# Two graph layers with mixtures of experts: x3 of layer 0 read from PSUM once with a ScalarE share, a shorter reciprocal root, and layer 1's first norms in side steps

### What does this kernel compute?

```python
# layer 0, graph part
h = n1 @ W.T + b                        # n1 = layernorm(x)
hp = leaky_relu(adj @ h, 0.2)
g = sigmoid(concat(n1, hp) @ gate_w.T + gate_b)
x3 = x + g * n1 + (1 - g) * hp
# layer 1, graph part
hp = prelu(adj @ (n1 @ W.T + b), alpha)
x3 = x + hp
# both layers, expert part: 8 experts, 2 per token, hidden size 256 and 512
z = layernorm(layernorm(x3))            # layer 0; layer 1 has gains per expert
w, e = softmax of the top 2 of the router's logits
x = x3 + sum_k w_k * (gelu(z @ W1[e_k] + b1[e_k]) @ W2[e_k] + b2[e_k])
```

### What was edited?

In layer 0, x3 = x + g n1 + (1 - g) hp was made from `dif` = n1 - hp and `x + hp`, each read from PSUM, and a third pass. Since x = n1 * std + mean, ScalarE now makes `dif` = n1 * ka + mean with ka = std + g, which equals x + g n1 (`blend`), and VectorE makes x3 = (1 - g) hp + dif in one pass that reads hp from PSUM. For that, hp's three groups have three PSUM banks instead of two, and both halves of n1's transpose share one bank. The group 0 of `hp_rows` moves to the end of the batch's own aggregation, the halves of the transpose are apart, and `combine` runs in one piece ahead of the statistics of the next x, in both layers. In layer 1 ScalarE's norm no longer waits for `combine`. The reciprocal root has one step with tuned constants and one of higher order, seven instructions after the guess instead of nine, and the first norm also stores the means. Layer 1's first norms become steps of VectorE, five at most per tile from tile 59 on, beside the tiles' own work; ScalarE's second one follows after the expert stage, and the second batch's results are loaded at the tiles 65 and 66.

```diff
--- before.py
+++ after.py
@@ -47,8 +47,8 @@
 EARLY = EARLY_B * NODES * TOPK // TILE - E
 CLEAR = EARLY + (EARLY_B * NODES * TOPK - EARLY * TILE + E * (TILE - 1)) // TILE
 LATE = NTILES - EARLY
-NEXT_HI, NEXT_B1, NEXT_LN = 36, 50, (62, 67)
-XRING, BESIDE = 4, 3
+NEXT_HI, NEXT_B1, NEXT_X, NEXT_LN = 36, 50, 59, 66
+XRING, BESIDE = 4, (3, 5)
 ZRING, YRING = 12, 8
 assert EARLY % 8 == 0 and EARLY <= EARLY_B * NODES * TOPK // TILE - (E - 1)
 
@@ -69,13 +69,13 @@
 GROUPS = ((0, 3), (3, 6), (6, 8))
 
 
-NEWTON, ROOT_GUESS = 3, float(0x5F3759DF)
+ROOT_GUESS, ROOT_A, ROOT_B, ROOT_C = float(0x5F1FFFF9), 0.703952253 * 2.38924456, 0.703952253, 0.375
 BN1_ALL = (T, T + 2)
 Y_ADDED = 2
-NRM_RATE = tuple(10 + 3 * NEWTON + k for k in (0, 1))
-NRM_ALL = tuple(k + 1 for k in NRM_RATE)
-CMB_GROUP, CMB_USED, CMB_ALL = (4, 3), (12, 7), (12 + 4 + T, 7)
-R1_GAP, R1_ALL = (13, 10), (18, 15)
+NRM_RATE = (17, 18)
+NRM_ALL = tuple(k + 2 for k in NRM_RATE)
+CMB_GATE, CMB_KA, CMB_ALL = 3, 7, (10 + T, 7)
+R1_GAP, R1_ALL = (12, 10), (17, 15)
 R2_BASE, R2_ALL = 6, 10
...
@@ -436,8 +438,8 @@
                             load_rows(1, k // 2)
                         if i in (CLEAR + ZRING, CLEAR + ZRING + 1):
                             load_results(0, i - CLEAR - ZRING)
-                        if i in (NTILES - 2, NTILES - 1):
-                            load_results(1, i - NTILES + 2)
+                        if i in (NEXT_X + 6, NEXT_X + 7):
+                            load_results(1, i - NEXT_X - 6)
                     else:
                         k = i - PADS_AT - PADS
...
@@ -474,8 +476,8 @@
 
             def ln1(l, n):
                 y, j = LY[l], n % 2
-                if n >= 2:
-                    act.wait_ge(y.cmb, CMB_ALL[l] * (n - 2) + CMB_USED[l])
+                if l == 0 and n >= 2:
+                    act.wait_ge(y.blend, T * (n - 1))
                 normalise(y, 0, n, n1[j], xin[n % XRING])
 
             def weights_done(l, experts):
@@ -487,7 +489,7 @@
                 y = LY[l]
                 for hf in range(2):
                     act.wait_ge(y.t1_ready, 2 * n + hf + 1)
-                    act.activation(n1T[:, 512 * hf:512 * hf + 512], trb[hf][:, :], ACT.Copy).then_inc(y.t1_done, 1)
+                    act.activation(n1T[:, 512 * hf:512 * hf + 512], trb[0][:, :], ACT.Copy).then_inc(y.t1_done, 1)
 
             def ln2(l, n):
                 y = LY[l]
@@ -505,8 +507,16 @@
                 act.activation(zrow16[j][:, :, 0, 0:D], z[:, :, :], ACT.Copy).then_inc(y.zhi, 1)
 
             def gate_exp(n):
-                act.wait_ge(LY[0].cmb, CMB_ALL[0] * n + CMB_USED[0])
+                act.wait_ge(LY[0].cmb, CMB_ALL[0] * n + CMB_GATE)
                 act.activation(ge[:, :], gl[:, :], ACT.Exp, scale=-1.0).then_inc(LY[0].gate_e, 1)
+
+            def blend(n):
+
+                y = LY[0]
+                act.wait_ge(y.cmb, CMB_ALL[0] * n + CMB_KA)
+                for t in range(T):
+                    act.activation(dif[:, t, :], n1[n % 2][:, t, :], ACT.Identity, bias=means[:, n % 4, t:t + 1],
+                                   scale=ka[:, t:t + 1]).then_inc(y.blend, 1)
 
             def acc_evac(l, b, hf):
                 y = LY[l]
@@ -552,14 +562,15 @@
                     weights_done(0, E)
                 else:
                     weights_done(1, E // 2)
+                    ln1(1, 1)
                     act.wait_ge(LY[0].yT_ps, NTILES)
                     weights_hi(1, 0)
                 for b in range(NB):
-                    if b >= 1:
-                        if l == 0:
-                            gate_exp(b - 1)
-                        if b < NB - 1:
-                            ln1(l, b + 1)
+                    if b >= 1 and l == 0:
+                        gate_exp(b - 1)
+                        blend(b - 1)
+                    if 1 <= b < NB - 1:
+                        ln1(l, b + 1)
                     acc_evac(l, b, 0)
                     if b < NB - 1:
                         t1_evac(l, b + 1)
...
@@ -633,14 +645,15 @@
         def _(pe):
             ident = col("ident_gate")[:, 0:P]
 
-            def t1(l, n):
+            def t1(l, n, hf):
 
                 y, j = LY[l], n % 2
                 pe.wait_ge(y.norm[0], n + 1)
-                for hf in range(2):
-                    for t in range(4):
-                        ins = pe.transpose(trb[hf][:, t * P:t * P + P], n1[j][:, 4 * hf + t, :], ident)
-                    ins.then_inc(y.t1_ready, 1)
+                if n + hf >= 1:
+                    pe.wait_ge(y.t1_done, 2 * n + hf)
+                for t in range(4):
+                    ins = pe.transpose(trb[0][:, t * P:t * P + P], n1[j][:, 4 * hf + t, :], ident)
+                ins.then_inc(y.t1_ready, 1)
 
             def h_rows(l, n, groups):
 
@@ -679,14 +692,11 @@
                 y = LY[l]
                 for g in groups:
                     a, c = GROUPS[g]
+                    pe.wait_ge(y.hT_ready, 2 * n + (1 if g == 0 else 2))
                     if n >= 1 and g == 0:
-                        pe.wait_ge(y.cmb, CMB_ALL[l] * (n - 1) + CMB_USED[l])
-                    if g == 2:
-                        pe.wait_ge(y.cmb, CMB_ALL[l] * n + CMB_GROUP[l])
-                    else:
-                        pe.wait_ge(y.hT_ready, 2 * n + g + 1)
+                        pe.wait_ge(y.cmb, CMB_ALL[l] * n)
                     for t in range(a, c):
-                        ins = pe.matmul(pb[g % 2][:, (t - a) * WX[l]:(t - a + 1) * WX[l]], hT[:, t * P:t * P + P],
+                        ins = pe.matmul(hpb[g][:, (t - a) * WX[l]:(t - a + 1) * WX[l]], hT[:, t * P:t * P + P],
                                         idx_w[l][:, :], start=True, stop=True)
                     ins.then_inc(y.hp_ready, 1)
 
...
                         ranks(l, b - 2)
                     if b >= 1:
-                        hp_rows(l, b - 1, (0, 1))
-                    go(2, 4)
-                    if b >= 1:
-                        hp_rows(l, b - 1, (2,))
-                    go(4, 11)
+                        hp_rows(l, b - 1, (1, 2))
+                    go(2, 9)
                     if b < NB - 1:
-                        t1(l, b + 1)
+                        t1(l, b + 1, 0)
+                    go(9, 11)
+                    if b < NB - 1:
+                        t1(l, b + 1, 1)
                     go(11, 13)
                     if b < NB - 1:
                         h_rows(l, b + 1, (0, 1))
                     go(13, 15)
                     if b < NB - 1:
                         h_rows(l, b + 1, (2,))
+                    if b == 0 and l == 0:
+                        pe.wait_ge(y.b1_done, 1)
+                    hp_rows(l, b, (0,))
                     go(15, 16)
                 ranks(l, NB - 2)
-                hp_rows(l, NB - 1, (0, 1, 2))
+                hp_rows(l, NB - 1, (1, 2))
                 ranks(l, NB - 1)
 
...
@@ -883,14 +897,22 @@
                 v, t, r = (x[:, a:top, :] for x in (ln_v, ln_t, ln_r))
                 yield from steps.link(V.tensor_scalar(r.bitcast(i32), v.bitcast(i32), 1, None, ALU.logical_shift_right))
                 yield from steps.link(V.tensor_scalar(r.bitcast(i32), r.bitcast(i32), -1.0, ROOT_GUESS, ALU.mult, ALU.add))
-                for _ in range(NEWTON):
-                    yield from steps.link(tt_(t, r, r, ALU.mult))
-                    yield from steps.link(V.scalar_tensor_tensor(out=t, in0=t, scalar=-0.5, in1=v, op0=ALU.mult, op1=ALU.mult))
-                    yield from steps.link(V.scalar_tensor_tensor(out=r, in0=t, scalar=1.5, in1=r, op0=ALU.add, op1=ALU.mult))
+                yield from steps.link(tt_(t, r, r, ALU.mult))
+                yield from steps.link(V.scalar_tensor_tensor(out=t, in0=t, scalar=-ROOT_C * ROOT_B, in1=v,
+                                                             op0=ALU.mult, op1=ALU.mult))
+                yield from steps.link(V.scalar_tensor_tensor(out=r, in0=t, scalar=ROOT_C * ROOT_A, in1=r,
+                                                             op0=ALU.add, op1=ALU.mult))
+                yield from steps.link(tt_(t, r, r, ALU.mult))
+                yield from steps.link(V.scalar_tensor_tensor(out=t, in0=t, scalar=-1.0 / ROOT_C ** 2, in1=v,
+                                                             op0=ALU.mult, op1=ALU.mult))
+                yield from steps.link(V.scalar_tensor_tensor(out=t, in0=t, scalar=10.0 / 3.0, in1=t,
+                                                             op0=ALU.add, op1=ALU.mult))
+                yield from steps.link(V.scalar_tensor_tensor(out=r, in0=t, scalar=5.0, in1=r, op0=ALU.add, op1=ALU.mult))
                 steps.put(V.scalar_tensor_tensor(out=ln_m[:, a:c, :], in0=two_mean, scalar=-0.5,
-                                                 in1=ln_r[:, a:c, :], op0=ALU.mult, op1=ALU.mult), 1 if first else 2)
+                                                 in1=ln_r[:, a:c, :], op0=ALU.mult, op1=ALU.mult), 1 if first else 3)
```

(45 more changed lines are left out.)

### Where does the old version spend its time?

One profiled execution on the slowest core, in us unless ns is written; L12 is line 12 of the kernel. 1 busy time (PEld: TensorE's weight loads), 2 busy tenths in 40 slices (PEclk: granted clock), 3 DMA queues, 4 the chain that ended last, 5 costly groups with the idle time before them and its releaser, 6 DMA issues.

```text
span 912.1 us, 17527 instructions
## 1 busy us (share of the span) xinstructions
PE 721.9 (79%) x4806; PEld 517.2 (57%) x4806; DVE 743.3 (81%) x2388; ACT 425.7 (47%) x985; POOL 576.5 (63%) x544
## 2 busy tenths in 40 slices
PE   3988899873667788945988888886688999999950
PEld 3554455442555576834544444543477889998840
DVE  6599999988967669878668888767897899998885
ACT  4244444424444446534425444434555666666630
POOL 0007777776777777775403666667777777777771
PEclk9999999975989989987999999987799999999995
DMA  9676776552135677852497889625113454445727
GB/s 346 240 300 244 273 273 242 232 140 70 46 100 151 173 207 249 248 169 64 156 408 292 303 310 319 228 75 167 48 47 104 129 158 144 134 136 172 232 90 288
DMA packets 97898, 175.69 MB, mean 193 GB/s; under 512 B 14288, under 2 KB 60368, under 8 KB 97808
## 3 DMA queue, kind: packets, MB, share of 16 engines
q1 hardware_dynamic: 79376, 134.71, 45.2%
q0 software_dynamic: 17280, 35.69, 11.3%
q10 hardware_dynamic: 1152, 4.19, 1.2%
HBM read 122.30 MB, written 52.23 MB: 191 GB/s over the span
## 4 chain that ended last, share of the span: by engine, by line
POOL 33%; DVE 28%; PE 16%; issue 13%; DMA 5%; ACT 4%; SPq 0%; POOLq 0%; ACTq 0%; DVEq 0%
POOL yq L1331 28%; PE bank L673 9%; POOL zq L1320 6%; ACT n L471 2%; PE bank L657 2%; DVE st L966 2%; DVE xin L964 2%; DVE zrow L1110 2%; PE bank L689 2%; DMA yq<-adj,zrb 2%; DVE h L997 1%; DVE x L1101 1%; DVE zrow L1111 1%; PE bank L714 1%; DVE ln_t L887 1%
## 5 line engine op out<-in xcount | busy, mean ns | idle before, releaser
L1320 POOL DMA_INDIRECT zq<-zrow,idx x256 | 263.8, 1030 | 222.2 <-DVE idx L1063 145.4
L673 PE MATMUL bank<-adj,h 128*128 128x512 f32 x512 | 244.9, 620 | 1.1 <-DVE h L997 1.1
L591 ACT ACTIVATE adj<-bank,b1tab 128x256 f32<-128x256 f32 x426 | 170.8, 472 | 124.0 <-PE bank L786 102.2
L1331 POOL DMA_INDIRECT yq<-adj,zrb x144 | 158.3, 1100 | 50.2 <-issue 42.7
L786 PE MATMUL bank<-adj,w1mem 128*128 128x256 f16 x1278 | 170.0, 280 | 18.7 <-DVE adj L1256 18.5
L1331 POOL DMA_INDIRECT yq<-dif,zrb x140 | 154.2, 1102 | 44.4 <-issue 40.9
L795 PE MATMUL bank<-adj,w2mem 128*128 128x256 f16 x1278 | 165.8, 276 | 1.2 <-DVE adj L1265 1.1
L673 PEld LDWEIGHTS bank<-adj,h 128*128 128x128 f32 x512 | 97.2, 202 | 96.3 <-issue 87.6
L786 PEld LDWEIGHTS bank<-adj,w1mem 128*128 x1278 | 120.4, 100 | 36.0 <-issue 21.3
L1265 DVE TENSOR_TENSOR adj<-adj 128x512 f16<-128x512 f32 (+1 forms) x142 | 136.7, 962 | 4.9
L795 PEld LDWEIGHTS bank<-adj,w2mem 128*128 x1278 | 125.8, 99 | 17.1 <-issue 2.5
(11 more groups left out here) (202 smaller groups left out, 799.5 us busy)
## 6 DMA issues: line engine op xcount, KB each, us to landing
adj<-in_adj_dram SPq DMA_DIRECT2D x60, 1024.0 KB, 10.8
zrb<-zq SPq DMA_DIRECT2D x142, 130.0 KB, 2.5
yin<-yq SPq DMA_DIRECT2D x18, 512.0 KB, 7.0
xs<-x SPq DMA_DIRECT2D x16, 512.0 KB, 3.3
xin<-xs SPq DMA_DIRECT2D x12, 512.0 KB, 5.0
adj<-yq SPq DMA_DIRECT2D x10, 512.0 KB, 6.0
xin<-in_x_dram SPq DMA_DIRECT2D x8, 512.0 KB, 5.1
zq<-zrow,idx POOLq DMA_INDIRECT x256, 3.1
```

The source lines that it names most:

```text
L591: ins = act.activation(stage[l].h32[k][:, 256 * c:256 * c + 256], hid_ps[k][c // 2][:, 256 * (c % 2):256 * (c % 2) + 256], ACT.Gelu, bias= ...
L673: ins = pe.matmul(acc[hf][:, :], h[j][:, t, 0:D], adjs[(b + l) % 2][:, t, 512 * hf:512 * hf + 512], start=(t == 0), stop=(t == T - 1))
L1320: pool.indirect_dma_start(out=zq[l], out_offset=bass.IndirectOffsetOnAxis(ap=idx[b % 2][:, t, k:k + 1], axis=0), in_=zrow[b % 2][:, t, k, ...
L1331: pool.indirect_dma_start(out=yq[l], out_offset=bass.IndirectOffsetOnAxis(ap=zr[i % ZRING][:, s, D:D + 1].bitcast(u32), axis=0), in_=stage ...
```

### How fast was the old version?

| what | value |
|---|---|
| median of 3 runs | 914.1 us (914.01 to 916.4) |
| the profiled execution, its span | 914.26 us, 912.1 us |
| busy: PE, DVE, ACT, POOL | 79%, 81%, 47%, 63% |
| mean granted TensorE clock | 0.914 of full speed |
| layer 0's graph stage, 80 to 160 us: DVE busy in each 20 us | 18.44, 18.75, 18.39, 18.53 us |
| the same: PE busy; POOL busy | 16.7 to 18.0 us; 14.5 to 15.4 us |
| period of a batch there (statistics of x at 71.43 and 94.57 us) | 23.1 us |
| layer 1's graph stage, 500 to 560 us: DVE busy in each 20 us | 17.96, 16.19, 16.27 us |
| period of a batch there (sums of x and results at 492.05, 515.87 and 539.69 us) | 23.8 us |
| DMA share there | 0.83, 0.86, 0.89 |
| last tiles of layer 0's experts, 420 to 440 us: PE, DVE, POOL busy, clock | 9.60, 14.25, 10.64 us, 0.74 |

### Faster or slower?

The edit saved 1.0% of the run time.

The changed kernel takes 905.47 us (median of 10 runs, 901.59 to 910.5) beside 914.57 us for the kernel before (10 runs): a ratio of 0.9897, with a 95% interval of 0.9869 to 0.9924. That is 9 us faster, where 22 us were forecast, and 905.5 us lie outside the range of 882 to 904 us. The profiled execution took 907.76 us with a span of 906.0 us.

The account below looks back on a forecast made before the run. The prediction took VectorE to bound layer 0's graph stage, with GpSimd's sends and the DMA share limiting the gains. Layer 0, layer 1 and the last tiles gave 6 + 12 + 4 = 22 us, so 892 us, range 882 to 904.

Parts of the forecast that it names:

- VectorE sets the pace of layer 0.: Layer 0's graph stage: VectorE bounds it, working 18.4 to 18.9 of each 20 us; a batch takes 23.1 us.
- ScalarE gives back all but 0.9 us per batch: Layer 0: of a gate about 4 us earlier, ScalarE's delayed norm leaves 0.9 us per batch; seven batches, 6 us.
- about 2 us per batch, 12 us: Layer 1's graph stage: ScalarE's wait for combine goes; GpSimd's sends and DMA share allow about 2 us per batch, 12 us.
- Last tiles of layer 0, 4 us.: Layer 0's last tiles: inline norms emptied GpSimd's queue, once for 5.32 us; spread in steps they give 4 us.
- The stage that follows passes it on in full.: Behind layer 1's sends: GpSimd's returns are a gapless row, so layer 1's 12 us arrive at the end in full.
- The strongest way to the other side: Layer 0 batches grow 1.5 us as TensorE awaits the norm, DMA contention holds layer 1's period; 920 us, slower 0.03.

### Why was the prediction wrong?

The forecast was 22 us of gain; 9 us were measured (914.57 to 905.47 us, ratio 0.9897). The main cause is that the work removed from VectorE became time only down to the next path, and two other paths were as long or nearly so. One was there before the change, a loop: TensorE from `hp_rows` over the aggregation to the last `h_rows` (17.1 us in the batches traced, a half-clock stretch of TensorE in them), then VectorE over the last evacuation of h, the rest of the routing and the rows to hT (6.1 us). It takes 23.2 us in batches in which TensorE's clock falls to half for a while, and 21.5 us at full clock. The other is new: ScalarE's blend ahead of the next norm, 23.5 us from one gate exponential to the next. With the blend and the norm in the other order (a third n1 buffer) and hT evacuated ahead of the rows, the changed kernel takes 876.3 us, with the first edit alone 897.4 and with the second alone 904.0.

- **"VectorE sets the pace of layer 0."** Right for the kernel before. VectorE worked 21.5 of 23.13 us and waited at most 0.27 us at a time, and with the loop cut, by moving hT ahead of the rows in the kernel before, the time stayed: 913.6 us, ratio 0.9982. What the step missed is the next bound. It took that to be GpSimd, but the loop lay at about 22.1 us with a nearly full clock (an estimate, from the 0.99 us that TensorE stood inside it). The size was missed too: VectorE's work fell by 2.7 us per batch, where about 3.4 us were counted.
- **Layer 0: "ScalarE gives back all but 0.9 us per batch", 6 us of gain.** This is the step that failed first. The last send of layer 0's graph stage ends 5.1 us later (258.0 us, before 252.9), so the term was wrong in sign. The prediction saw the blend delay the norm, but followed the delay only to the evacuation behind it and not on: the norm releases TensorE's transposes, these the last `h_rows`, and VectorE, in order, puts most of the routing and the rows behind the evacuation of that group. From one gate exponential to the next this makes 1.05 us of gate, 3.22 of blend, 3.24 of norm, 8.15 of TensorE, 5.38 of VectorE to hT and 2.50 to the next gate, 23.54 us in all (119.80 to 143.34 us in the trace). The fifth period of the sends, 26.0 us, was the other loop with TensorE at half clock: `hp_rows` and the 14 matmuls behind it took 10.5 us instead of 7.4. What made the first 25.0 us long is open. With x3 made on VectorE again and all else as changed, the stage ends at 249.3 us and the kernel takes 900.7 us; with the blend kept and the norm ahead of it, 249.5 us and 897.4 us.
- **Layer 1: "about 2 us per batch, 12 us".** The removed wait was real: ScalarE's 9.66 us before the norm are gone, and VectorE's 2.53 us before hT are 0.7 at most. But the sends became only 5.1 us shorter, with a mean period of 23.1 us (before 24.0), as the loop above then held: three of the first four periods were 23.1 to 23.2 us with a half-clock stretch in them, and one was 21.5 us without. The next bound was taken to be GpSimd and the DMA load. It was not: with hT ahead of the rows TensorE stands at most 0.75 us instead of 2.45 before `hp_rows`, its clock stays full, the period is 21.2 us and GpSimd issues without a pause. Most of that gain is the clock's, as the loop took 21.5 us at full clock before this edit too.
- **Last tiles of layer 0, 4 us.** Right in mechanism and size. The returns became 4.7 us shorter, and with the norms written inline again they take 191.3 us instead of 187.5 and the kernel 909.3 us, 3.8 us more.
- **"The stage that follows passes it on in full."** Right: layer 1's returns take 213.9 us, before 214.3.
- **The strongest way to the other side**, TensorE waiting in order for the later norm, with 1.5 us more per batch of layer 0, took place in part. TensorE waited 1.8 us for the norm in most batches, and the mean period of layer 0 rose by 1.2 us, from 23.1 to 24.3. Its other half, DMA contention that holds layer 1, did not: with hT ahead of the rows a batch of layer 1 took 21.2 us at a DMA share of 0.96. The prediction named it at 920 us and gave "slower" a chance of 0.03.

The Trainium skill's page "Perfetto Trace Analysis", section "Identifying the Most-Contended Engine", advises to optimize the engine with the highest occupancy first. By that rule VectorE was right to be relieved, and the trace agrees that it set the pace of layer 0 before; yet 2.7 us less of its work per batch gave layer 0 nothing here. The same page's section "Optimization Strategy" says that the same gap repeating on an engine can mean too few buffers for the next tile. The trace agrees: TensorE's wait before the transposes came in five batches in a row, 1.7 to 1.8 us each, and a third buffer for n1, which allowed the norm to go ahead, brought 8 us.

### What carries over to other kernels?

When an engine at 93% busy seems to set a period, look also for loops that cross engines and have the same length: add up the pieces of the chain of waits from one use of a line to its next, and ask of each what its in-order engine has placed behind it. A gain counts only down to the longest of these; two of nearly equal length have to be cut together, as here, where 1.4 us (within the spread of the runs) and 8.0 us alone became 29 us together. Compare the same loop in batches with a full and with a fallen clock: if it is shorter with the full clock, as here by 1.7 us, the stand of TensorE ahead of it costs more than its own length. Work moved to an engine with idle time belongs behind what that engine does for others, and if a buffer forces the other order, the buffer is part of the move.

### What did the runs show of the hardware?

In the changed kernel with hT ahead of the rows, TensorE stood 3.97 us for a norm. The next 2 us had a granted clock of 0.50, the lower of its two levels (1.2 GHz), and the following 3 us had 0.77, and four transposes that took 0.66 us in the changed kernel took 1.11 us. In the changed kernel, with a wait of 1.82 us at the same place, the clock stayed at 1.00. So a wait moved onto TensorE was paid again in slower matmuls, and layer 0's mean period went from 24.3 to 25.8 us, though how much of that the clock made and how much the rest was not measured apart.

The length of the one stand does not decide it. In layer 1 of the changed kernel TensorE stood 2.45 us before `hp_rows` in each batch. In one batch the clock was 0.50 in the aggregation behind it, 14 matmuls took 7.71 us, and the period was 23.17 us; in the next it stayed at 1.00, and the period was 21.48 us. The same two values, 21.5 us at a mean clock of 1.00 and 23.2 us at 0.93, return in layer 1 in three further kernels (third n1 buffer, no blend, inline norms). In the kernel before, a stand of 1.57 us was followed by a clock of 0.50. Which of the stands is followed by the half clock stays open here.

The Trainium skill's page "TensorE: Matmul & The Clock Gate", section "What's actually happening", says that the throttled clock is the default and activity releases it. This case agrees in so far as the half-clock stretches told of here lie behind stands of TensorE (1.57 to 3.97 us), and the clock came back to 1.00 while TensorE worked on.

GpSimd's 16 sends of a batch, without a pause, took 20.3 us in layer 0 (89.9 to 110.2 us in the run with both edits) and 21.2 us in layer 1, under the heavier DMA load of the latter (0.95 beside 0.82).
